# Two fields side by side in the row halves of the array, instead of two halves of one weight's columns

## The chip, the cores and the metric

The kernel runs on one core of a Trainium2 chip. The metric is its device time in microseconds. Three runs took 689.64 to 690.34 us, median 690.02 us.

## The reference

```python
# r_feature_emb: (2048, 32, 64) float32, W: (496, 64, 64) float32
PAIRS = list(combinations(range(32), 2))          # 496 pairs i < j
v_i, v_j = feature_emb[:, idx_i, :], feature_emb[:, idx_j, :]
proj = jnp.einsum('bpd,ped->bpe', v_i, W)
return proj * v_j                                 # (2048, 496, 64)
```

For each pair of fields (i, j), field i of a batch row is projected by the pair's own 64 x 64 matrix and the result is multiplied element by element with field j. The output is 2048 x 496 x 64 float32, 260 MB.

## The kernel before

The batch is worked off in 16 tiles of 128 rows. The weights stay in SBUF for the whole run (`w_turned`); `v` holds a tile's 32 fields, in two buffers. TensorE transposes pairs of neighbouring fields into `turned` (L209), eight at a time (a group), and ScalarE copies the group into `s_turned` (L261). There are 32 such windows a tile in four groups, each field once in the lower and once in the upper 64 rows; a column of zeros before the first field makes that possible.

The contraction is only 64 deep, so a matmul uses half of the array's rows, and two are issued side by side. Before the change, both belong to the same field i: the lower rows hold its weights for the even output elements, the upper rows those for the odd ones. A step (`cut_steps`) is up to 16 pairs of one field i: two matmuls of up to 512 columns, one per half, into two PSUM banks (L231). There are 42 steps a tile with 46 such pairs of matmuls; three units of PSUM (`UNITS`) are used in turn, and TensorE waits on `unit_read` of the step three before.

VectorE multiplies a step's PSUM result with the fields j and writes `out_chunk` (L333). Since even and odd elements stand in separate banks, it writes and reads SBUF with a step of two elements. Ten steps a tile (`relief`, every fourth) go another way: ScalarE copies the PSUM result (L269), and GpSimd multiplies it in SBUF (L303).

The output leaves in six chunks a tile. `out_chunk` is a ring of four slots. The SP queue waits for a chunk's last VectorE step and for GpSimd's relief steps in it (L179 to L181), and issues the store (L182). VectorE and ScalarE wait for the store four chunks before (L155) before they write a slot. At a tile's first chunk SP also issues the load of the next tile's fields (L178). All DMAs, the 20 weight loads at the start (L169) among them, are issued by SP in program order.

Of the kernel before, what the change touches and what calls it, by code (L numbers as in the profile page):

```python
# [13 lines left out]
S_RING = 4  # L14
W_PIECES = [16] * 8 + [32] * 11 + [16]
W_FIRST = 2
OUT_RING = 4
CHUNKS = 6
RELIEF_EVERY = 4
V_FIRST = 8  # L20


def cut_steps(fields, most):

    steps = []
    for i in range(fields - 7):
        left, j = fields - 1 - i, i + 1
        n = -(-left // -(-left // most))
        while left:
            size = min(n, left)  # L30
            steps.append([(i, j, size, 0)])
            j += size
            left -= size
    for members in ([fields - 7, fields - 6], [fields - 5, fields - 4, fields - 3, fields - 2]):
        at, step = 0, []
        for i in members:
            step.append((i, i + 1, fields - 1 - i, at))
            at += fields - 1 - i
        steps.append(step)
    return steps  # L40


def bilinear_interaction(nc, emb, w, out):
# [3 lines left out]
    NF = F - 1  # L47
    HD = D // 2
    steps = cut_steps(F, 2 * BANK // D)
    NS = len(steps)  # L50
    sizes = [sum(n for _, _, n, _ in step) for step in steps]
    first_pair = [sum(sizes[:t]) for t in range(NS)]

    w_first = [sum(W_PIECES[:k]) for k in range(len(W_PIECES) + 1)]

    chunks = [[] for _ in range(CHUNKS)]
    for t in range(NS):
        chunks[min(CHUNKS - 1, (first_pair[t] + sizes[t] // 2) * CHUNKS // NP)].append(t)
    chunk_of = {t: c for c, ts in enumerate(chunks) for t in ts}
    chunk_pairs = [sum(sizes[t] for t in ts) for ts in chunks]  # L60
# [6 lines left out]
    NG = F // TURNED  # L67
    needs_group = [(step[-1][0] + 1) // TURNED for step in steps]
    done_with = [max(t for t in range(NS) if steps[t][0][0] // TURNED == g) + 1 for g in range(NG)]


    first_of = {i: min(t for t in range(NS) if steps[t][0][0] == i) for i in range(NF - 7)}
    turn_after = {first_of[TURNED * g]: g + 1 for g in range(NG - 1)} | {first_of[TURNED * (NG - 1) - TURNED // 2]: NG}
# [7 lines left out]

    needs_w = [next(k for k in range(len(W_PIECES)) if w_first[k + 1] >= first_pair[t] + sizes[t]) for t in range(NS)]

    assert w_first[-1] == NP and w.shape == (P, NP * HD) and 2 * D == P and TILES % 2 == 0 and TILES >= 6
    assert NS % UNITS == 0 and 2 * CHUNKS % OUT_RING == 0 and NG == S_RING
# [4 lines left out]
    def cols(first, n):  # L90
        return slice(first * D, (first + n) * D)

    def padded(first, n):
        return cols(first + 1, n)

    def by_parity(ap):
        return ap.rearrange("p (x h) -> p h x", h=2)

    with ExitStack() as ctx:  # L99
# [5 lines left out]

        w_turned = sb("w_turned", [P, NP * HD])
        v = [sb(f"v{b}", [P, D + F * D]) for b in range(2)]
        s_turned = sb("s_turned", [P, S_RING, TURNED, P])
# [7 lines left out]
        pad_cleared = sem("pad_cleared")  # L116
# [35 lines left out]
        def chunk(b, t):  # L152
            return out_chunk[:, slot(b, chunk_of[t])]

# [8 lines left out]
        def in_chunk(t):  # L163
            first = first_pair[chunks[chunk_of[t]][0]]
            return (first_pair[t] - first) * D

        def load_w(eng, k):
            columns = slice(w_first[k] * HD, w_first[k + 1] * HD)
            eng.dma_start(w_turned[:, columns], w[:, columns]).then_inc(w_loaded[k], 16)  # L169

        @block.sync
        def _(sp):

            def tile(r, b, last=False):
                s = 2 * r + b
                for c, ts in enumerate(chunks):
                    if c == (1 if is_first(r, b) else 0) and not last:
                        sp.dma_start(v[1 - b][:, padded(0, F)], emb_rows[s + 1]).then_inc(v_loaded[1 - b], 16)  # L178
# [3 lines left out]
                    sp.dma_start(out_rows[s, :, cols(first_pair[ts[0]], chunk_pairs[c])],  # L182
                                 chunk(b, ts[0])[:, cols(0, chunk_pairs[c])]).then_inc(stored[b][c], 16)

            sp.dma_start(v[0][:, padded(0, V_FIRST)], emb_rows[0][:, cols(0, V_FIRST)]).then_inc(v_first_loaded[0], 16)
            for k in range(W_FIRST):
                load_w(sp, k)
            sp.dma_start(v[0][:, padded(V_FIRST, F - V_FIRST)],
                         emb_rows[0][:, cols(V_FIRST, F - V_FIRST)]).then_inc(v_first_loaded[1], 16)
            for k in range(W_FIRST, len(W_PIECES)):  # L190
                load_w(sp, k)
            for s in range(TILES):
                tile(s // 2, s % 2, last=s == TILES - 1)
            for own in stored:
                for done in own:
                    sp.wait_ge(done, 16 * TILES // 2)

        @block.tensor
        def _(pe):

            def turn_group(r, b, g):

                if is_first(r, b):
                    pe.wait_ge(v_first_loaded[min(g, 1)], 16)
                    if g > 0:
                        pe.wait_ge(group_kept[g - 1], 1)
                for k in range(TURNED):
                    bank, at = k * P // BANK, k * P % BANK
                    last = pe.transpose(turned[:, bank, at:at + P], v[b][:, cols(g * TURNED + k, 2)], identity[:])  # L209
                last.then_inc(group_turned[g], 1)  # L210

            def project(r, b, t, last_tile):
# [13 lines left out]
                for i, _, n, at in steps[t]:  # L226
                    pair = first_pair[t] + at
# [16 lines left out]
            pe.wait_ge(pad_cleared, 2)  # L244
# [9 lines left out]
        def _(act):  # L254

            def keep_group(r, b, g):
                s = 2 * r + b
                act.wait_ge(group_turned[g], s + 1)
                if not is_first(r, b):
                    act.wait_ge(proj_ready[done_with[g] - 1], s)  # L260
                nc.scalar.copy(s_turned[:, g].rearrange("p k x -> p (k x)"),  # L261
                               turned[:].rearrange("p h x -> p (h x)")).then_inc(group_kept[g], 1)

            def relieve(r, b, t):

                wait_chunk_free(act, r, b, chunk_of[t])
                act.wait_ge(proj_ready[t], 2 * r + b + 1)  # L267
                (_, _, n, _), = steps[t]
                nc.scalar.copy(by_parity(chunk(b, t)[:, in_chunk(t):in_chunk(t) + n * D]),  # L269
                               proj[:, t % UNITS, :, 0:n * HD]).then_inc(unit_read[t], 1)  # L270

# [16 lines left out]
        def _(pool):  # L288
# [4 lines left out]
            for b in range(2):  # L293
                nc.gpsimd.memset(v[b][:, 0:D], 0.0).then_inc(pad_cleared, 1)  # L294

            def multiply(r, b, t):
                if is_first(r, b) and t == relief[0]:
                    for part_loaded in v_first_loaded:
                        pool.wait_ge(part_loaded, 16)
                pool.wait_ge(unit_read[t], 2 * r + b + 1)  # L300
                (_, j, n, _), = steps[t]
                product = chunk(b, t)[:, in_chunk(t):in_chunk(t) + n * D]
                nc.gpsimd.tensor_tensor(product, product, v[b][:, padded(j, n)], ALU.mult).then_inc(relief_ready, 1)  # L303
# [13 lines left out]
        def _(dve):  # L317

            def super_tile(r, b):
                s = 2 * r + b  # L320
                for t in range(NS):
# [9 lines left out]
                    for _, j, n, at in steps[t]:  # L331
                        to = in_chunk(t) + at * D
                        last = nc.vector.tensor_tensor(by_parity(chunk(b, t)[:, to:to + n * D]),  # L333
                                                       proj[:, t % UNITS, :, at * HD:(at + n) * HD],
                                                       by_parity(v[b][:, padded(j, n)]), ALU.mult)
# [25 lines left out]
```

## Time and profile before

| what | value |
|---|---|
| median of three runs | 690.02 us |
| the profiled execution: its time, its span | 688.88 us, 686.8 us |
| mean granted TensorE clock, as a share of full speed | 0.959 |
| busy: TensorE, VectorE, ScalarE, GpSimd | 587.2, 458.6, 206.3, 301.8 us |
| DMA: moved, mean rate over the span | 285.16 MB, 415 GB/s |

A page is one execution on the chip. Busy time is the time an engine had an instruction in work; a DMA share is the mean busy share of the core's sixteen DMA engines, and GB/s what they moved. The chain of waits starts from the last instruction and goes back to whatever released each one. A store's time to landing runs from its issue to the last of its sixteen parts. A float32 matmul leaves two records in the trace, so 92 matmuls a tile are 184 records.

### The profile page before, as it was taken

How to read it: one execution, taken by the hardware profiler on the slowest of the kernel's cores; microseconds unless marked ns; L12 is line 12 of the kernel's file. 1: busy time of each engine (PE TensorE's matmuls, PEld its weight loads, DVE VectorE, ACT ScalarE, POOL GpSimd, SP SyncE). 2: the span in 40 equal slices, each digit the busy share in tenths (PEclk: the TensorE clock that was granted, in tenths of full speed). 3: DMA queues.
4: the chain of work that ended last, by engine and by line, in shares of the span. 5: the costliest groups of instructions: out<-in, count | busy, mean ns of one | idle time of the engine just before them, and what ended most of it. 6: DMA issues, size and time to landing. Idle time of an engine off the chain costs nothing.

```text
span 686.8 us, 8677 instructions
## 1 busy us (share of the span) xinstructions
PE 587.2 (85%) x3456; PEld 309.0 (45%) x3456; DVE 458.6 (67%) x576; ACT 206.3 (30%) x225; POOL 301.8 (44%) x168
## 2 busy tenths in 40 slices
PE   6989897998979988797998979989798988889960
PEld 3553454544444453444544435444454534445440
DVE  1857686685756767676675857857577766666860
ACT  3332232332323332232332223323132332223320
POOL 1635354353534535344453544535345454443530
PEclk9999999999999999999999999999899999999995
DMA  8999999999999999999999999999999999999994
GB/s 325 425 433 426 430 430 431 429 416 437 421 430 431 421 434 412 436 424 428 426 400 426 403 433 430 397 428 407 432 408 398 434 434 428 420 429 417 423 433 178
DMA packets 19166, 285.16 MB, mean 415 GB/s; under 512 B 2128, under 2 KB 2128, under 8 KB 4944
## 3 DMA queue, kind: packets, MB, share of 16 engines
q1 hardware_dynamic: 19152, 284.96, 98.4%
q8 instruction: 10, 0.16, 0.1%
q14 instruction: 4, 0.03, 0.0%
HBM read 24.90 MB, written 260.05 MB: 415 GB/s over the span
## 4 chain that ended last, share of the span: by engine, by line
DMA 46%; PE 37%; POOL 5%; ACT 4%; DVE 3%; issue 1%; ACTq 0%; DVEq 0%; SPq 0%
DMA out_dram<-out_chunk 46%; PE proj L231 30%; PE turned L209 7%; POOL out_chunk L303 5%; ACT out_chunk L269 3%; DVE out_chunk L333 3%; ACT s_turned L261 1%; DMA v<-emb_dram 1%; ACTq L281 0%; DVEq L99 0%; SPq L181 0%; ACTq L267 0%; DVEq L340 0%
## 5 line engine op out<-in xcount | busy, mean ns | idle before, releaser
L333 DVE TENSOR_TENSOR out_chunk<-proj,v 128x704 f32<-128x704 f32 (+11 forms) x576 | 458.6, 842 | 208.6 <-PE proj L231 122.2
L231 PE MATMUL proj<-w_turned,s_turned 64*128 64x320 f32 (+15 forms) x2944 | 521.2, 487 | 73.5 <-DVE out_chunk L333 63.4
L303 POOL TENSOR_TENSOR out_chunk<-out_chunk,v 128x640 f32<-128x640 f32 (+7 forms) x160 | 301.0, 1881 | 361.4 <-ACT out_chunk L269 361.4
L231 PEld LDWEIGHTS proj<-w_turned,s_turned 64*128 64x128 f32 x2944 | 250.1, 189 | 305.5 <-DVE out_chunk L333 132.0
L269 ACT COPY out_chunk<-proj 128x640 f32<-128x640 f32 (+7 forms) x160 | 143.2, 895 | 350.8 <-PE proj L231 230.8
L261 ACT COPY s_turned<-turned 128x1024 f32<-128x1024 f32 x64 | 64.8, 1013 | 104.5 <-PE turned L209 103.5
L209 PEld LDWEIGHTS turned<-identity,v 128*128 128x128 f32 x512 | 58.9, 148 | 51.4 <-issue 51.4
L209 PE MATMUL turned<-identity,v 128*128 128x128 f32 x512 | 74.8, 292 | 5.3 <-DMA v<-emb_dram 5.3
L261 ACT ACT_TABLE_LOAD x1 | 1.3, 1283 | 0.7 <-PEq L350 0.7
L291 POOL TENSOR_SCALAR_AFFINE_SELECT identity<-identity 128x128 f32<-128x128 f32 x1 | 0.3, 294 | 0.2 <-POOL identity L289 0.2
L289 POOL MEMSET identity<- 128x128 f32 x1 | 0.2, 205 | 0.3 <-POOLq L350 0.3
L294 POOL MEMSET v<- 128x64 f32 x2 | 0.2, 152 | 0.0
L350 POOL MEMSET const-float32-0.0<- 128x1 f32 x1 | 0.1, 99 | 0.2 <-issue 0.2
L350 POOL MEMSET const-bfloat16-1.0<- 128x1 bf16 x1 | 0.1, 102 | 0.0
L350 POOL MEMSET const-uint8-127<- 128x1 uint8 x1 | 0.1, 102 | 0.0
L350 POOL MEMSET const-float32-1.0<- 128x1 f32 x1 | 0.1, 99 | 0.0
## 6 DMA issues: line engine op xcount, KB each, us to landing
out_dram<-out_chunk SPq DMA_DIRECT2D x16, 3040.0 KB, 22.3
out_dram<-out_chunk SPq DMA_DIRECT2D x16, 2912.0 KB, 22.5
out_dram<-out_chunk SPq DMA_DIRECT2D x16, 2688.0 KB, 17.1
out_dram<-out_chunk SPq DMA_DIRECT2D x16, 2496.0 KB, 18.7
out_dram<-out_chunk SPq DMA_DIRECT2D x16, 2432.0 KB, 19.1
out_dram<-out_chunk SPq DMA_DIRECT2D x16, 2304.0 KB, 22.0
v<-emb_dram SPq DMA_DIRECT2D x15, 1024.0 KB, 20.5
w_turned<-w_dram SPq DMA_DIRECT2D x11, 512.0 KB, 11.8
```

The costliest lines, as they stand in the source:

```text
L209: last = pe.transpose(turned[:, bank, at:at + P], v[b][:, cols(g * TURNED + k, 2)], identity[:])
L231: last = pe.matmul(proj[:, t % UNITS, half, at * HD:(at + n) * HD], s_turned[rows, window // TURNED, window % TURNED, :], w_turned[rows, p ...
L261: nc.scalar.copy(s_turned[:, g].rearrange("p k x -> p (k x)"), turned[:].rearrange("p h x -> p (h x)")).then_inc(group_kept[g], 1)
L269: nc.scalar.copy(by_parity(chunk(b, t)[:, in_chunk(t):in_chunk(t) + n * D]), proj[:, t % UNITS, :, 0:n * HD]).then_inc(unit_read[t], 1)
L289: nc.gpsimd.memset(identity[:], 0.0).then_inc(identity_cleared, 1)
L291: nc.gpsimd.affine_select(out=identity[:], in_=identity[:], compare_op=ALU.not_equal, fill=1.0, base=0, pattern=[[-1, P]], channel_multipl ...
L294: nc.gpsimd.memset(v[b][:, 0:D], 0.0).then_inc(pad_cleared, 1)
L303: nc.gpsimd.tensor_tensor(product, product, v[b][:, padded(j, n)], ALU.mult).then_inc(relief_ready, 1)
L333: last = nc.vector.tensor_tensor(by_parity(chunk(b, t)[:, to:to + n * D]), proj[:, t % UNITS, :, at * HD:(at + n) * HD], by_parity(v[b][:, ...
L350: nc = bacc.Bacc("TRN2", target_bir_lowering=False, num_devices=1)
```

## The change

The upper and lower halves of the array now hold different fields. Row m stands for the fields 2m (lower rows) and 2m + 1 (upper rows); a step is row m with up to eight partner fields j. The lower matmul gives the pairs (2m, j), the upper one the pairs (2m + 1, j), each with all 64 output elements, up to 512 columns. Only the pair (2m, 2m + 1) has no upper companion (`leads`): the upper matmul begins one partner later, and in the last step, field 30 with 31, there is none. So only 16 windows are turned a tile, in two groups, and there is no column of zeros. There are 39 steps with 40 lower and 39 upper matmuls.

VectorE multiplies both halves in one instruction with the same partner fields, read twice (`unsqueeze`, `to_broadcast`), and writes two strips of the chunk that lie F - 2 - 2m pairs apart; the leading pair of a row takes an instruction of its own. Relief is the second step of each of the rows 0 to 9; GpSimd has the same two strips. The chunks are cut at rows (`CHUNK_ENDS`): 61, 110, 94, 78, 87 and 66 pairs. The weights are stored with even fields in the lower and odd fields in the upper rows; the last load is of the lower half alone. The first load of fields brings 16 fields, not 8.

```diff
-W_PIECES = [16] * 8 + [32] * 11 + [16]
+W_PIECES = [8] * 8 + [16] * 12
-RELIEF_EVERY = 4
-V_FIRST = 8
+CHUNK_ENDS = [1, 3, 5, 7, 10, 16]
+RELIEF_ROWS = 10
+V_FIRST = 16
...
-    steps = cut_steps(F, 2 * BANK // D)
+    steps = cut_steps(F, BANK // D)
...
+    def pair_of(i, j):
+        return i * (F - 1) - i * (i - 1) // 2 + j - i - 1
+    def w_even(m, j):
+        return m * F - m * m + j - 2 * m - 1
+    def w_odd(m, j):
+        return m * (F - 1) - m * m + j - 2 * m - 2
+    def leads(m, j):
+        return 1 if j == 2 * m + 1 else 0
...
-    relief = [t for t in range(NS) if t % RELIEF_EVERY == 0 and len(steps[t]) == 1]
+    relief = [t for t in range(1, NS) if len(steps[t]) == 1 and leads(*steps[t - 1][0][:2]) and steps[t][0][0] == steps[t - 1][0][0]
+              and steps[t][0][0] < RELIEF_ROWS]
...
+    turn_after = {first_of[TURNED // 2]: 1, first_of[TURNED + 2]: NG}
...
+        def product(b, t, m, j, n):
+            return both_rows(place(b, t, 2 * m, j), n, F - 2 - 2 * m)
+        def fields(b, j, n):
+            return v[b][:, cols(j, n)].unsqueeze(1).to_broadcast([P, 2, n * D])
...
-                    last = pe.transpose(turned[:, bank, at:at + P], v[b][:, cols(g * TURNED + k, 2)], identity[:])
+                    last = pe.transpose(turned[:, bank, at:at + P], v[b][:, cols(2 * (g * TURNED + k), 2)], identity[:])
...
+                        skip = leads(m, j) if half else 0
+                        if skip == n:
+                            continue
                         rows = slice(half * HALF, (half + 1) * HALF)
-                        window = i + 1 - half
-                        last = pe.matmul(proj[:, t % UNITS, half, at * HD:(at + n) * HD],
-                                         s_turned[rows, window // TURNED, window % TURNED, :],
-                                         w_turned[rows, pair * HD:(pair + n) * HD], start=True, stop=True)
+                        w_at = w_odd(m, j + skip) if half else w_even(m, j)
+                        last = pe.matmul(proj[:, t % UNITS, half, cols(at + skip, n - skip)],
+                                         s_turned[rows, m // TURNED, m % TURNED, :],
+                                         w_turned[rows, cols(w_at, n - skip)], start=True, stop=True)
...
+                nc.gpsimd.tensor_tensor(product(b, t, m, j, n), product(b, t, m, j, n), fields(b, j, n),
+                                        ALU.mult).then_inc(relief_ready, 1)
...
+                        if lead:
+                            last = nc.vector.tensor_tensor(place(b, t, 2 * m, j), proj[:, t % UNITS, 0, cols(at, 1)],
+                                                           v[b][:, cols(j, 1)], ALU.mult)
+                        if n > lead:
+                            last = nc.vector.tensor_tensor(product(b, t, m, j + lead, n - lead),
+                                                           proj[:, t % UNITS, :, cols(at + lead, n - lead)],
+                                                           fields(b, j + lead, n - lead), ALU.mult)
```

On TensorE, a tile begins so before (from the second tile on; x8 is four steps of two matmuls, one of the sixteen-pair steps stands first):

```order
L231 MATMUL proj<-w_turned,s_turned 128x512 x2
L209 MATMUL turned<-identity,v 128x128 x8
L231 MATMUL proj<-w_turned,s_turned 128x480 x8
L231 MATMUL proj<-w_turned,s_turned 128x448 x8
L231 MATMUL proj<-w_turned,s_turned 128x416 x8
L231 MATMUL proj<-w_turned,s_turned 128x384 x8
L209 MATMUL turned<-identity,v 128x128 x8
```

and so after; lower and upper matmul of a row's first step differ by the leading pair:

```order
L243 MATMUL proj<-w_turned,s_turned 128x512
L243 MATMUL proj<-w_turned,s_turned 128x448
L243 MATMUL proj<-w_turned,s_turned 128x512 x4
L243 MATMUL proj<-w_turned,s_turned 128x448 x2
L243 MATMUL proj<-w_turned,s_turned 128x512
L243 MATMUL proj<-w_turned,s_turned 128x448
L243 MATMUL proj<-w_turned,s_turned 128x512 x4
L243 MATMUL proj<-w_turned,s_turned 128x320 x2
```

The lower and upper matmuls still alternate; the transposes of the tile's own second group now stand behind its seventeenth step, and the next tile's first group behind its thirty-third.

SP's queue of one tile before, the load of the next tile's fields and six stores (elements per partition, 64 to a pair):

```order
L178 DMA v<-emb_dram 128x2048
L182 DMA out_dram<-out_chunk 128x4864
L182 DMA out_dram<-out_chunk 128x6080
L182 DMA out_dram<-out_chunk 128x4608
L182 DMA out_dram<-out_chunk 128x5824
L182 DMA out_dram<-out_chunk 128x5376
L182 DMA out_dram<-out_chunk 128x4992
```

and after:

```order
L188 DMA v<-emb_dram 128x2048
L192 DMA out_dram<-out_chunk 128x3904
L192 DMA out_dram<-out_chunk 128x7040
L192 DMA out_dram<-out_chunk 128x6016
L192 DMA out_dram<-out_chunk 128x4992
L192 DMA out_dram<-out_chunk 128x5568
L192 DMA out_dram<-out_chunk 128x4224
```

The order on SP is the same; the second store is the largest, and the first and the last are smaller than before.

## Rows read from the trace of the kernel before

**Rows 1.** The page, part 1: busy time of each engine.

```profile
span 686.8 us, 8677 instructions
...
PE 587.2 (85%) x3456; PEld 309.0 (45%) x3456; DVE 458.6 (67%) x576; ACT 206.3 (30%) x225; POOL 301.8 (44%) x168
```

**Rows 2.** The page, part 3: DMA queues.

```profile
q1 hardware_dynamic: 19152, 284.96, 98.4%
q8 instruction: 10, 0.16, 0.1%
...
HBM read 24.90 MB, written 260.05 MB: 415 GB/s over the span
```

**Rows 3.** Windows; the last three columns are TensorE clock, DMA share, GB/s.

```profile
100.00:590.00 490.00, 432.52 (x2572) 227.43 (x2568) 338.94 (x428) 151.44 (x166) 223.45 (x119) 0.97 1.00 423
668.00:676.00 8.00, 0.00 (x0) 0.00 (x0) 0.00 (x0) 0.00 (x0) 0.00 (x0) 0.51 0.96 413
676.00:681.00 5.00, 0.00 (x0) 0.00 (x0) 0.00 (x0) 0.00 (x0) 0.00 (x0) 0.50 0.15 65
681.00:686.80 5.80, 0.00 (x0) 0.00 (x0) 0.00 (x0) 0.00 (x0) 0.00 (x0) 0.50 0.05 21
```

**Rows 4.** Chain that ended last, in order: start us, us, what.

```profile
98.84 18.86 DMA out_dram<-out_chunk
...
594.04 21.09 DMA out_dram<-out_chunk
...
641.55 19.93 DMA out_dram<-out_chunk
```

**Rows 5.** The page, part 6: DMA issues, KB each, median us to landing.

```profile
out_dram<-out_chunk SPq DMA_DIRECT2D x16, 2912.0 KB, 22.5
out_dram<-out_chunk SPq DMA_DIRECT2D x16, 2688.0 KB, 17.1
out_dram<-out_chunk SPq DMA_DIRECT2D x16, 2496.0 KB, 18.7
...
out_dram<-out_chunk SPq DMA_DIRECT2D x16, 2304.0 KB, 22.0
v<-emb_dram SPq DMA_DIRECT2D x15, 1024.0 KB, 20.5
```

**Rows 6.** SP's timeline at the end, and the last store's time to landing.

```profile
662.19 5.32 SPq L182 DMA_DIRECT2D out_dram<-out_chunk  x2
...
out_dram<-out_chunk SPq DMA_DIRECT2D x1, 2496.0 KB, 19.2
```

**Rows 7.** Groups by line and form: busy us, mean ns, idle before.

```profile
L209 PE MATMUL turned<-identity,v 128*128 128x128 f32 x512 | 74.8, 292 | 5.3 <-DMA v<-emb_dram 5.3
L333 DVE TENSOR_TENSOR out_chunk<-proj,v 128x960 f32<-128x960 f32 x64 | 71.1, 1152 | 44.8 <-PE proj L231 44.8
L231 PE MATMUL proj<-w_turned,s_turned 64*128 64x416 f32 x320 | 68.2, 539 | 0.3
...
L261 ACT COPY s_turned<-turned 128x1024 f32<-128x1024 f32 x64 | 64.8, 1013 | 104.5 <-PE turned L209 103.5
...
L303 POOL TENSOR_TENSOR out_chunk<-out_chunk,v 128x1024 f32<-128x1024 f32 x16 | 38.0, 2372 | 53.5 <-ACT out_chunk L269 53.5
...
L269 ACT COPY out_chunk<-proj 128x1024 f32<-128x1024 f32 x16 | 17.4, 1086 | 52.6 <-PE proj L231 35.0 <-DMA out_dram<-out_chunk 17.7
...
L333 DVE TENSOR_TENSOR out_chunk<-proj,v 128x64 f32<-128x64 f32 x16 | 3.4, 215 | 0.0
```

**Rows 8.** SP's timeline: the first store.

```profile
19.64 0.35 SPq L182 DMA_DIRECT2D out_dram<-out_chunk  x1
```

**Rows 9.** Windows of the start.

```profile
0.00:3.00 3.00, 0.00 (x0) 0.00 (x0) 0.00 (x0) 1.28 (x1) 0.88 (x8) 1.00 0.18 57
3.00:5.00 2.00, 0.00 (x0) 0.00 (x0) 0.00 (x0) 0.00 (x0) 0.00 (x0) 1.00 0.71 220
```

More of the change, by code:

```diff
@@ L13 @@
 TURNED = 8
-S_RING = 4
-W_PIECES = [16] * 8 + [32] * 11 + [16]
+W_PIECES = [8] * 8 + [16] * 12
 W_FIRST = 2
+W_GAP = 512
 OUT_RING = 4
-CHUNKS = 6
-RELIEF_EVERY = 4
-V_FIRST = 8
+CHUNK_ENDS = [1, 3, 5, 7, 10, 16]
+CHUNKS = len(CHUNK_ENDS)
+RELIEF_ROWS = 10
+V_FIRST = 16
 def cut_steps(fields, most):
     steps = []
-    for i in range(fields - 7):
-        left, j = fields - 1 - i, i + 1
+    for m in range(fields // 2):
+        left, j = fields - 1 - 2 * m, 2 * m + 1
         n = -(-left // -(-left // most))
@@ L30, in cut_steps @@
             size = min(n, left)
-            steps.append([(i, j, size, 0)])
+            steps.append([(m, j, size, 0)])
             j += size
             left -= size
[L34 to L40, printed above, removed]
+    (m, j, n, _), = steps[-3]
+    (m_after, j_after, n_after, _), = steps[-2]
+    assert n + n_after <= most
+    return steps[:-3] + [[(m, j, n, 0), (m_after, j_after, n_after, n)]] + steps[-1:]
 def bilinear_interaction(nc, emb, w, out):
@@ L80, in bilinear_interaction @@
             later_order.append(("v", turn_after[t]))
-    needs_w = [next(k for k in range(len(W_PIECES)) if w_first[k + 1] >= first_pair[t] + sizes[t]) for t in range(NS)]
-    assert w_first[-1] == NP and w.shape == (P, NP * HD) and 2 * D == P and TILES % 2 == 0 and TILES >= 6
-    assert NS % UNITS == 0 and 2 * CHUNKS % OUT_RING == 0 and NG == S_RING
+    w_end = [max(w_even(m, j + n) for m, j, n, _ in step) for step in steps]
+    needs_w = [next(k for k in range(len(W_PIECES)) if w_first[k + 1] >= end) for end in w_end]
+    assert w_end[-1] == WP and WP - W_PIECES[-1] == w_odd(F // 2 - 1, F)
+    assert w.shape[0] == P and 2 * D == P and TILES % 2 == 0 and TILES >= 6
+    assert NS % UNITS == 0 and 2 * CHUNKS % OUT_RING == 0 and NG == 2
     assert all(chunks) and all(set(chunks[c]) - set(relief) for c in range(CHUNKS))
@@ L91, in cols, with both_rows @@
         return slice(first * D, (first + n) * D)
[L93 to L97, printed above, removed]
+    def both_rows(first, n, rows_apart):
+        return bass.AP(first.tensor, first.offset, [first.ap[0], [rows_apart * D, 2], [1, n * D]])
     with ExitStack() as ctx:
@@ L104, in sem @@
             return ctx.enter_context(nc.semaphore(name))
-        w_turned = sb("w_turned", [P, NP * HD])
-        v = [sb(f"v{b}", [P, D + F * D]) for b in range(2)]
-        s_turned = sb("s_turned", [P, S_RING, TURNED, P])
+        w_turned = sb("w_turned", [P, WP * D])
+        v = [sb(f"v{b}", [P, F * D]) for b in range(2)]
+        s_turned = sb("s_turned", [P, NG, TURNED, P])
         out_chunk = sb("out_chunk", [P, OUT_RING, OUT_PAIRS * D])
@@ L161, in wait_chunk_free, with place @@
                 eng.wait_ge(stored[pb][c + CHUNKS - OUT_RING], (pr + 1) * 16)
-        def in_chunk(t):
-            first = first_pair[chunks[chunk_of[t]][0]]
-            return (first_pair[t] - first) * D
+        def place(b, t, i, j):
+            c = chunk_of[t]
+            at = pair_of(i, j) - chunk_first[c]
+            return out_chunk[:, slot(b, c), cols(at, 1)]
+        def product(b, t, m, j, n):
+            return both_rows(place(b, t, 2 * m, j), n, F - 2 - 2 * m)
+        def fields(b, j, n):
+            return v[b][:, cols(j, n)].unsqueeze(1).to_broadcast([P, 2, n * D])
         def load_w(eng, k):
-            columns = slice(w_first[k] * HD, w_first[k + 1] * HD)
-            eng.dma_start(w_turned[:, columns], w[:, columns]).then_inc(w_loaded[k], 16)
+            rows = slice(0, HALF if k == len(W_PIECES) - 1 else P)
+            columns = cols(w_first[k], W_PIECES[k])
+            eng.dma_start(w_turned[rows, columns], w[rows, columns]).then_inc(w_loaded[k], 16)
         @block.sync
@@ L243, in _ @@
             pe.wait_ge(identity_ready, 1)
-            pe.wait_ge(pad_cleared, 2)
             super_tile(0, 0)
@@ L267, in relieve @@
                 act.wait_ge(proj_ready[t], 2 * r + b + 1)
-                (_, _, n, _), = steps[t]
-                nc.scalar.copy(by_parity(chunk(b, t)[:, in_chunk(t):in_chunk(t) + n * D]),
-                               proj[:, t % UNITS, :, 0:n * HD]).then_inc(unit_read[t], 1)
+                (m, j, n, _), = steps[t]
+                nc.scalar.copy(product(b, t, m, j, n), proj[:, t % UNITS, :, cols(0, n)]).then_inc(unit_read[t], 1)
             def super_tile(r, b, last=False):
@@ L292, in _ @@
                                     pattern=[[-1, P]], channel_multiplier=1).then_inc(identity_ready, 1)
-            for b in range(2):
-                nc.gpsimd.memset(v[b][:, 0:D], 0.0).then_inc(pad_cleared, 1)
             def multiply(r, b, t):
@@ L300, in multiply @@
                 pool.wait_ge(unit_read[t], 2 * r + b + 1)
-                (_, j, n, _), = steps[t]
-                product = chunk(b, t)[:, in_chunk(t):in_chunk(t) + n * D]
-                nc.gpsimd.tensor_tensor(product, product, v[b][:, padded(j, n)], ALU.mult).then_inc(relief_ready, 1)
+                (m, j, n, _), = steps[t]
+                nc.gpsimd.tensor_tensor(product(b, t, m, j, n), product(b, t, m, j, n), fields(b, j, n),
+                                        ALU.mult).then_inc(relief_ready, 1)
             def super_tile(r, b):
@@ L330, in super_tile @@
                     dve.wait_ge(proj_ready[t], s + 1)
[L331 to L335, printed above, removed]
+                    for m, j, n, at in steps[t]:
+                        lead = leads(m, j)
+                        if lead:
[5 more added lines that the diff above has]
+                                                           fields(b, j + lead, n - lead), ALU.mult)
                     last.then_inc(unit_read[t], 1)
@@ L350 @@
     nc = bacc.Bacc("TRN2", target_bir_lowering=False, num_devices=1)
-    pairs, width, depth = L0_rec_W.shape
-    by_parity_of_row = np.asarray(L0_rec_W).reshape(pairs, width // 2, 2, depth).transpose(2, 3, 0, 1)
-    w_turned = np.ascontiguousarray(by_parity_of_row.reshape(2 * depth, pairs * width // 2))
+    B, fields, D = r_feature_emb.shape
+    columns = [np.asarray(L0_rec_W)[[i * (fields - 1) - i * (i - 1) // 2 + j - i - 1
+                                     for i in range(parity, fields, 2) for j in range(i + 1, fields)]]
+               for parity in range(2)]
+    w_turned = np.zeros((2 * D, columns[0].shape[0] * D + W_GAP), np.float32)
+    for parity, chosen in enumerate(columns):
+        w_turned[parity * D:(parity + 1) * D, 0:chosen.shape[0] * D] = chosen.transpose(2, 0, 1).reshape(D, -1)
     arrays = {"emb_dram": np.ascontiguousarray(r_feature_emb), "w_dram": w_turned}
```

41 lines of the change are left out of this document (16 added, 25 removed).

## The prediction

> **What bounds the kernel now.** I read the page from the top. Part 1 has no engine at its limit: over 16 batch tiles TensorE is busy 587.2/16 = 36.7 us a tile, VectorE 28.7, GpSimd 18.9, ScalarE 12.9, in a span of 686.8 us, or 42.9 us a tile [rows 1]. Part 3 has the limit: the data queue fills 98.4% of sixteen DMA engines' span with 285.16 MB, nearly all of it the output (260.05 MB written) [rows 2]. The windows say the same by stretch: a DMA share of 1.00 and 423 GB/s from 100 to 590 us [rows 3]. The reader should see that the DMA share is still 0.96 from 668 to 676 us, where all five engines are idle: stores are queued, and nothing is left to compute.
>
> The next five microseconds matter more. From 676 to 681 us the rate is 65 GB/s, and from 681 to the end 21 GB/s [rows 3]. Sixteen engines at 423 GB/s move 26.4 GB/s each, so at the end one or two are working and the others have finished some 10 us earlier. A store counts as done when its last engine is done, and the ring of four slots waits for that. So the bound is the slowest DMA engine.
>
> Its pace can be read from the chain of waits, which shows when a store landed completely. The first store of a tile landed at 98.84 + 18.86 = 117.70 us in tile 2 and at 594.04 + 21.09 = 615.13 us in tile 14 [rows 4]: 497.4/12 = 41.45 us a tile. A tile is 260.05/16 = 16.25 MB written plus one 1024 KB load, 17.30 MB, a sixteenth of it 1.081 MB: 26.1 GB/s. At the end the pace differs. The store issued at 641.55 us landed at 661.48 us [rows 4]; four more stand behind it (2304, 2912, 2688 and 2496 KB, a sixteenth of them 0.666 MB [rows 5]), and the last, issued at 667.18 us (the second of the two that end at 662.19 + 5.32), took 19.2 us, to 686.4 us [rows 6]. That is 24.9 us, 26.7 GB/s, mostly with the engines idle. At that pace a tile takes 40.4 us. So while the engines work, the slowest DMA engine is about 1.0 us a tile slower, some 16 us in all. This is the one term that a change in the engines' work could touch.
>
> **The change part by part.** *Bytes and transfers.* The same 496 pairs of 256 bytes go out per batch row, in six stores a tile as before; the weights are 256 columns of pairs below and 240 above, the same 8.13 MB in twenty loads. The queue's packets stay equal in number and bytes: 0 us. Only the cut changes: stores of 61, 110, 94, 78, 87 and 66 pairs (a pair is 32 KB of a store) for 76, 95, 72, 91, 84 and 78.
>
> *The ring with a store of 110 pairs.* With 32 pairs' worth of load a tile is 528 pair equivalents, 41.45/528 = 0.0785 us each. The 110 pairs can be written when the store four before it has landed, the 78 pairs of the tile before; then 87 + 66 + 32 + 61 = 246 equivalents are queued or being filled, 19.3 us. The engines need 110 x 0.0734 us (TensorE, below) = 8.1, plus a ScalarE copy of 1.09 and a GpSimd product of 2.37 [rows 7], 11.5 us. Spare: 7.8 us. So the queue doesn't run dry: 0 us.
>
> *TensorE.* A pair of matmuls in the two row halves leaves four records; the 416-column form has 320 records in 68.2 us, 0.85 us a pair [rows 7]. Before: 46 such pairs a tile. After: 40 (79 matmuls, one upper one left out), mean 16384/40 = 410 columns, about 0.85 us: 34.0 us. Transposes fall from 32 to 16 a tile at 74.8/512 = 0.146 us: 2.3 us. Together 36.3 us for 36.7, hidden under 41.45 us of DMA, so worth 0 by itself. Were the halves not to overlap, the cover would be gone; they lie in the same rows and separate banks as before.
>
> *VectorE.* 354 pairs instead of 372, in 45 instructions instead of 36. From 1152 ns for 960 elements and 215 for 64 [rows 7]: 1.046 ns an element and 148 ns an instruction, 23.7 + 6.7 = 30.4 us a tile. Hidden; it would show above 41.45.
>
> *ScalarE and GpSimd.* Ten relief steps a tile as before, with 142 pairs for 124, and two keeps of 1.01 us for four. ScalarE: 9088 elements at 1086/1024 ns is 9.6, plus 2.0, 11.7 us. GpSimd: 9088 x 2372/1024 = 21.1 us [rows 7]. Hidden. GpSimd's new form (two strips apart, the partner strip read twice) isn't in the trace: taken at 2.32 ns an element, bounded by that and twice that (4.6), since the nearest row is a plain product of the same size.
>
> *The start.* The first load is 512 KB, not 256 KB. TensorE waits 0.26 MB / 0.42 GB/s = 0.6 us longer. That is hidden: the loads before the first store are 8.13 + 2 x 1.05 = 10.2 MB and last until about 28 us, and the first store was issued at 19.64 us [rows 8]; the new one is smaller. In the first 5 us the DMA moved 57 x 3 + 220 x 2 kB = 0.6 MB [rows 9]; longer rows could move up to 0.26 MB more there. Bounds 0 and -0.6 us; I take -0.2.
>
> *The slowest DMA engine.* This is what remains. Instructions a tile (matmul and weight load each counted): 432 + 36 + 14 + 10 = 492 before, 348 + 45 + 12 + 10 = 415 after, 16% fewer; transposed groups read and kept are halved, and no write has a stride of two elements. The rows don't say which part of the engines' work costs that engine its 16 us: bounds 0 (none that changes) and -16 us (all). I take it in proportion to the instructions, 16 x 77/492 = -2.5 us, nearer the lower bound, because instruction packets are recorded hardly at all in the queue (0.1%) [rows 2] and the mean rate with engines idle, 413 GB/s, is no better than with them working [rows 3].
>
> A page of the Trainium skill speaks against this term: SBUF — State Buffer, section "SBUF: two separate sides", says that engine ports and DMA ports are disjoint, so a compute instruction can't slow a DMA. By that rule it is 0. The trace agrees for the mean rate (423 and 413 GB/s) and not for the last engine (26.1 and 26.7 GB/s).
>
> **Sum.** The profiled execution took 688.88 us (span 686.8), 1.1 us under the median of the runs, 690.02. 688.88 - 2.5 - 0.2 = 686.2; by the median 690.02 - 2.7 = 687.3 us.
>
> **Rivals.** (1) Nothing reaches the DMA. The engines' work is off the path and the slowest engine is slow by its place. For it: DMA share 1.00 and the mean rate; against it: the two paces of the last engine. 690.02 - 0.2 = 689.8 us. (2) Most of the last engine's loss goes, since it hangs on transposes or on strided writes: 690 - 10 = 680 us, where the other fifteen, done at 676, become the bound. Against it: matmuls, which stay, are most of the instructions. (3) Slower: GpSimd's two-strip product costs twice the row's time. 42.2 us a tile is over 41.45; stores wait for it, since each of the first five chunks holds relief steps. It decides from 4.56 ns an element (41.45 us over 9088); at twice, 0.75 us x 16 = +12, 702 us. For it: the form is new; against it: the elements lie in runs of 384 or more. The change could also not do what it says only if the halves ran one after the other: 54 us a tile; the order shows them side by side, and I give that no share of its own.
>
> **How the numbers follow.** Forecast 0.50 (its own range 685.0 to 688.9), rival 1 0.32, rival 2 0.08, rival 3 and other losses 0.10. A measurement of this kernel tells 0.2%, 1.4 us. Faster: 0.46 of the forecast and rival 2, 0.54. Same: 0.04 + 0.30 = 0.34. Slower: 0.12. The range runs from 682 (part of rival 2) to 691.2 us (rival 1 with 1.4 us on top).
>
> **What would show it.** Right: DMA share 1.00 in the middle, TensorE near 36 us a tile, GpSimd near 21, a tile of the chain at 41.2 to 41.4 us, and a tail at 20 to 60 GB/s of 7 to 8 us instead of 10. Rival 1: the same 41.45 us and 10 us. Rival 2: 40.5 us and a short tail. Rival 3: a DMA share under 0.98, GpSimd busy over 35 us a tile. The prediction is wrong if the middle's rate leaves 420 to 427 GB/s, which nothing here foresees.

## The result, and the profile after

The changed kernel takes 685.62 us (median of five runs, 684.94 to 686.73), against 689.64 us (689.39 to 690.34) of the kernel before: a ratio of 0.9947, 95% interval 0.9936 to 0.9958. By the ratio that is -3.7 us where -2.7 was predicted (the two medians are 4.0 us apart). Timed once more for a later comparison it gave 0.9959 [0.9946, 0.9972], or -2.8 us; where an experiment is set against the changed kernel below, the mean, 0.9953, stands for it. The profiled execution took 684.94 us.

First the page, part 1 (busy time of each engine) and part 3 (DMA queues), of the kernel after:

```profile
span 683.1 us, 7354 instructions
...
PE 546.3 (80%) x2784; PEld 288.2 (42%) x2784; DVE 445.1 (65%) x720; ACT 180.3 (26%) x193; POOL 337.0 (49%) x166
...
q1 hardware_dynamic: 19088, 284.96, 98.6%
q8 instruction: 8, 0.13, 0.1%
...
HBM read 24.90 MB, written 260.05 MB: 417 GB/s over the span
```

Beside [rows 1], 1323 instructions are gone: 1344 of TensorE's matmuls and weight loads, 34 of ScalarE's and GpSimd's, and 89 that the rows of busy time leave out (waits and the like), with 144 more on VectorE. Only GpSimd is nearer its limit (49% for 44%), and far from it. The queue carries the same 284.96 MB, at 98.6% for 98.4% [rows 2].

The windows (their last three columns are clock, DMA share, GB/s):

```profile
0.00:3.00 3.00, 0.00 (x0) 0.00 (x0) 0.00 (x0) 1.28 (x1) 0.70 (x6) 1.00 0.37 97
3.00:5.00 2.00, 0.00 (x0) 0.00 (x0) 0.00 (x0) 0.00 (x0) 0.00 (x0) 1.00 0.85 253
100.00:590.00 490.00, 406.75 (x2086) 213.55 (x2084) 331.53 (x538) 133.22 (x143) 251.10 (x120) 0.97 1.00 427
668.00:676.00 8.00, 0.00 (x0) 0.00 (x0) 0.00 (x0) 0.00 (x0) 0.00 (x0) 0.50 0.68 292
676.00:681.00 5.00, 0.00 (x0) 0.00 (x0) 0.00 (x0) 0.00 (x0) 0.00 (x0) 0.50 0.07 28
```

The middle has the same share, 1.00, with 427 for 423 GB/s [rows 3]. From 676 to 681 us, where 65 GB/s were moved before, 28 are: about what one engine of sixteen moves (427/16 = 26.7). The whole end has moved forward: 8 x 292 kB at 427 GB/s are 5.5 us, so the other engines finish near 673.5 us, and the last one 9.6 us later.

The chain of waits (start us, us, what):

```profile
300.35 21.63 DMA out_dram<-out_chunk
...
547.20 21.66 DMA out_dram<-out_chunk
```

The same store of a tile landed at 321.98 us and, six tiles later, at 568.86 us: 41.15 us a tile, for 41.45 before [rows 4]. Over some fourteen steady tiles 0.30 us is 4 us, so the gain lies in the pace of the queue.

The groups by line and form (busy us, mean ns), and SP's first store:

```profile
L243 PE MATMUL proj<-w_turned,s_turned 64*128 64x448 f32 x960 | 288.3, 572 | 13.6 <-DVE out_chunk L344 13.2
...
L309 POOL TENSOR_TENSOR out_chunk<-out_chunk,v 128x896 f32<-128x896 f32 x80 | 166.8, 2085 | 64.1 <-ACT out_chunk L280 64.1
L344 DVE TENSOR_TENSOR out_chunk<-proj,v 128x896 f32<-128x896 f32 x144 | 156.3, 1085 | 36.8 <-PE proj L243 36.0
...
L309 POOL TENSOR_TENSOR out_chunk<-out_chunk,v 128x1024 f32<-128x1024 f32 x48 | 113.3, 2360 | 250.3 <-ACT out_chunk L280 250.3
```

```profile
15.91 0.36 SPq L192 DMA_DIRECT2D out_dram<-out_chunk  x1
```

GpSimd's product over two strips takes 2360 ns for 1024 elements, as the plain one did (2372, [rows 7]); VectorE's two strips cost what an instruction of that length cost before (1.046 x 896 + 148 = 1085). The first store is issued 3.7 us sooner than in [rows 8], which by itself proves nothing: the loads are still under way.

### The profile page after: what moved, and what is told of

Its sections match the earlier page's. It is cut to its first block, busy times and chain, and to the rows that moved or that the text cites. A ratio compares the mean times of both kernels' runs of the same rounds, so it can differ in the third digit from the quotient of the medians.

```text
span 683.1 us, 7354 instructions
## 1 busy us (share of the span) xinstructions
PE 546.3 (80%) x2784; PEld 288.2 (42%) x2784; DVE 445.1 (65%) x720; ACT 180.3 (26%) x193; POOL 337.0 (49%) x166
## 3 DMA queue, kind: packets, MB, share of 16 engines
q1 hardware_dynamic: 19088, 284.96, 98.6%
## 4 chain that ended last, share of the span: by engine, by line
DMA 64%; PE 19%; POOL 6%; DVE 5%; ACT 2%; issue 1%; DVEq 0%; POOLq 0%; SPq 0%; ACTq 0%
DMA out_dram<-out_chunk 63%; PE proj L243 17%; POOL out_chunk L309 6%; DVE out_chunk L344 4%; ACT out_chunk L280 2%; PE turned L219 2%; DVE out_chunk L341 1%; DMA v<-emb_dram 1%; ACT s_turned L272 0%; DVEq L105 0%; POOLq L319 0%; SPq L191 0%; ACTq L278 0%; DVEq L337 0%; DVEq L351 0%
## 5 line engine op out<-in xcount | busy, mean ns | idle before, releaser
L243 PE MATMUL proj<-w_turned,s_turned 64*128 64x448 f32 (+4 forms) x2528 | 514.8, 540 | 111.5 <-DVE out_chunk L344 109.7
L309 POOL TENSOR_TENSOR out_chunk<-out_chunk,v 128x896 f32<-128x896 f32 (+2 forms) x160 | 336.3, 2112 | 319.8 <-ACT out_chunk L280 319.8
L344 DVE TENSOR_TENSOR out_chunk<-proj,v 128x896 f32<-128x896 f32 (+5 forms) x464 | 418.8, 926 | 44.1 <-PE proj L243 43.1
L243 PEld LDWEIGHTS proj<-w_turned,s_turned 64*128 64x128 f32 x2528 | 260.1, 196 | 349.5 <-DVE out_chunk L344 229.3
L280 ACT COPY out_chunk<-proj 128x896 f32<-128x896 f32 (+2 forms) x160 | 146.6, 916 | 414.0 <-PE proj L243 223.7
L341 DVE TENSOR_TENSOR out_chunk<-proj,v 128x64 f32<-128x64 f32 x256 | 56.1, 219 | 175.0 <-DMA out_dram<-out_chunk 140.6
L272 ACT COPY s_turned<-turned 128x1024 f32<-128x1024 f32 x32 | 32.4, 1012 | 60.1 <-PE turned L219 60.1
L219 PE MATMUL turned<-identity,v 128*128 128x128 f32 x256 | 35.8, 284 | 5.1 <-DMA v<-emb_dram 5.1
L219 PEld LDWEIGHTS turned<-identity,v 128*128 128x128 f32 x256 | 28.1, 143 | 25.1 <-issue 25.1
## 6 DMA issues: line engine op xcount, KB each, us to landing
out_dram<-out_chunk SPq DMA_DIRECT2D x16, 2496.0 KB, 21.6
out_dram<-out_chunk SPq DMA_DIRECT2D x16, 1952.0 KB, 21.6
```

What stands on the lines that cost most here:

```text
L243: last = pe.matmul(proj[:, t % UNITS, half, cols(at + skip, n - skip)], s_turned[rows, m // TURNED, m % TURNED, :], w_turned[rows, cols(w_ ...
L280: nc.scalar.copy(product(b, t, m, j, n), proj[:, t % UNITS, :, cols(0, n)]).then_inc(unit_read[t], 1)
L309: nc.gpsimd.tensor_tensor(product(b, t, m, j, n), product(b, t, m, j, n), fields(b, j, n), ALU.mult).then_inc(relief_ready, 1)
L341: last = nc.vector.tensor_tensor(place(b, t, 2 * m, j), proj[:, t % UNITS, 0, cols(at, 1)], v[b][:, cols(j, 1)], ALU.mult)
L344: last = nc.vector.tensor_tensor(product(b, t, m, j + lead, n - lead), proj[:, t % UNITS, :, cols(at + lead, n - lead)], fields(b, j + lea ...
```

## The experiments

The theory, A: each instruction that an engine executes slows the slowest DMA engine a little. The rivals: B, the traffic of the engines in SBUF does it (what matmuls and copies read and write there, strided writes among it); C, only the cut of the stores and the longer first load helped. D came up on the way: added ScalarE copies make the relief steps come later in a tile. Ratios are to the kernel before, with 95% intervals.

**More instructions without traffic.** The changed kernel with 100 ScalarE copies of one column added to each tile, ten behind each relief step:

```diff
+            def tiny(at, last):
+                for k in range(10):
+                    done = nc.scalar.copy(scratch[:, 10 * at + k:10 * at + k + 1], identity[:, k:k + 1])
...
+                tiny(relief.index(t), t == relief[-1])
```

> The changed kernel with 100 more ScalarE copies a tile, each of one column, ten behind each relief step; they leave all other work alone. Theory A (each instruction that an engine executes costs the slowest DMA engine a little; the change took 77 of 492 a tile away and about 3.5 us): 1600 more instructions at 2.0 to 2.9 ns, +3.2 to +4.6 us, 689 to 690 us. Theory B (SBUF traffic of the engines is what costs it) and theory C (the gain comes from the DMA side alone: the cut of the stores and the larger first load): 685.6 us, within 0.7 us, as long as the ring's spare of 7.8 us covers some 2 us more a relief step.

1.0002 [0.9993, 1.0011], 689.33 us: the whole gain is gone. The group of the copies, the windows, and the chain:

```profile
L272 ACT COPY scratch<-identity 128x1 f32<-128x1 f32 x1600 | 164.2, 191 | 0.0
```

```profile
100.00:590.00 490.00, 407.45 (x2070) 216.72 (x2068) 330.03 (x537) 240.24 (x1332) 249.41 (x120) 0.95 1.00 425
668.00:676.00 8.00, 0.00 (x0) 0.00 (x0) 0.00 (x0) 0.00 (x0) 0.00 (x0) 0.53 1.01 432
676.00:681.00 5.00, 0.00 (x0) 0.00 (x0) 0.00 (x0) 0.00 (x0) 0.00 (x0) 0.50 0.45 192
```

```profile
426.33 21.79 DMA out_dram<-out_chunk
...
509.06 21.77 DMA out_dram<-out_chunk
```

ScalarE is busy 240 of 490 us, far from its limit, and the DMA share stays at 1.00, yet two tiles now take 530.83 - 448.12 = 82.71 us, 41.36 each. Against 0.9953 that is 0.0049 of 689 us, 3.4 us for 1607 more instructions, 2.1 ns each.

**Half the dose.** The same with `range(5)`.

> As the run with 100 more one-column ScalarE copies a tile, with 50: a dose. Theory A: half of the +3.7 us measured there, 687.5 us. If the cost there came from the longer relief steps rather than from the number of instructions, little is left at half: 685.6 to 686.2 us.

0.9982 [0.9974, 0.9991]: +2.0 us for 807 instructions (+1.6 against the changed kernel timed beside it), 2.0 to 2.5 ns each. The loss grows with the count.

**On another engine.** 87 copies a tile on VectorE, three behind each step that isn't relief:

```diff
+                    for k in range(3):
+                        at = 3 * plain.index(t) + k
+                        done = nc.vector.tensor_copy(scratch[:, at:at + 1], identity[:, k:k + 1])
```

> The changed kernel with 87 more one-column copies a tile on VectorE, three behind each of its 29 steps; ScalarE and GpSimd stay as they are. Theory A (any engine's instructions cost the slowest DMA engine): 1392 x 2.2 ns = +3.1 us on 685.8, 688.9 us. Theory D (the runs with more ScalarE copies were slower because the relief steps came later): 685.8 us, within 0.9 us, as long as VectorE stays under some 38 us a tile.

0.9999 [0.999, 1.0007], as expected: +3.2 us for 1407 instructions, 2.3 ns. It is not ScalarE's doing, and D, which has the loss in the relief steps, falls.

```profile
L356 DVE COPY scratch<-identity 128x1 f32<-128x1 f32 x1392 | 122.4, 143 | 0.0
```

**Much traffic, few instructions.** 20 ScalarE copies of 1024 columns a tile, SBUF to SBUF:

```diff
+                for k in range(2):
+                    done = nc.scalar.copy(scratch[:, k], w_turned[:, 0:1024])
```

> The changed kernel with 20 more ScalarE copies a tile of 1024 columns from SBUF to SBUF, two behind each relief step: 10.5 MB read and 10.5 MB written a tile more, in few instructions. Theory B: several times the traffic that the change removed (some 3 MB a tile), so well above the kernel before, over 692 us. Theory A: 320 more instructions, +0.6 to +0.9 us, 686.4 us. Theory C: 685.6 us.

0.9981 [0.9972, 0.999]: +1.9 us. B, which wanted over 692 us, is refuted; of A's own price, 441 x 2.3 ns = 1.0 us, 0.9 us is left over. That is about as much as the intervals leave open, and whether it is traffic is not settled.

```profile
L288 ACT COPY scratch<-w_turned 128x1024 f32<-128x1024 f32 x320 | 320.4, 1057 | 0.0
```

**The DMA side alone.** The kernel before with the new cuts and the longer first load:

```diff
-V_FIRST = 8
+V_FIRST = 16
+CHUNK_FIELDS = [2, 6, 10, 14, 20, 32]
...
-        chunks[min(CHUNKS - 1, (first_pair[t] + sizes[t] // 2) * CHUNKS // NP)].append(t)
+        chunks[next(c for c, end in enumerate(CHUNK_FIELDS) if steps[t][0][0] < end)].append(t)
```

> The kernel before, with the DMA side of the change alone: stores cut at 61, 110, 94, 78, 87 and 66 pairs, and a first load of 16 fields; the engines' work stays. Theory C: all of the gain, 685.6 to 686.2 us. Theories A and B: only the start, about -0.3 us, 689.3 us.

0.9997 [0.9988, 1.0006]: -0.2 us, no change within the interval (-0.8 to +0.4 us). C is refuted.

**Strided writes back.** The changed kernel, in which VectorE and ScalarE write with a step of two elements:

```diff
+        def apart(ap):
+            row = ap.ap
+            return bass.AP(ap.tensor, ap.offset, [row[0], row[1], [1, 2], [2, row[2][1] // 2]])
```

> The changed kernel with VectorE and ScalarE writing the strips with a step of two elements again, as before the change (output elements land in another order within a strip). Instructions and bytes are the same. Theory B, if the strided writes are the costly part: back towards 689 us. Theories A and C: 685.6 us within 0.7 us.

0.9959 [0.9946, 0.9973], no different from the changed kernel (0.9953, 0.4 us apart). So the stride isn't what the change gained by.

**Shorter matmuls.** From the second tile on each matmul has a quarter of its columns:

```diff
+                        done = n - skip if is_first(r, b) else -(-(n - skip) // 4)
```

> The changed kernel with the same matmuls, each of them from the second tile on with a quarter of its columns (the rest of the product is left out, PSUM keeps what stood there). TensorE streams a quarter of the weights; instructions and all other work stay. Theory A (instructions cost the slowest DMA engine some 2.4 ns each): 685.6 us, within 0.9 us. Theory B (SBUF traffic of the engines): 12 MB a tile less read, well over what the change took away, 682 us or less.

0.9968 [0.9959, 0.9977]: 1.0 us slower than the changed kernel, a little more than the 0.9 us that A allowed, where B wanted 3.6 us less. So what the matmuls read and write doesn't set the pace. The mean granted clock of the profiled run was 0.57, near the 1.2 GHz level. The DMA share and rate in the middle (the last two columns) did not gain:

```profile
100.00:590.00 490.00, 328.87 (x2078) 255.70 (x2078) 323.51 (x537) 132.09 (x143) 250.17 (x120) 0.54 1.00 425
```

**Fewer matmuls.** From the second tile on the upper matmuls are left out:

```diff
-                        if skip == n:
+                        if skip == n or (half and not is_first(r, b)):
```

> The changed kernel without the upper matmuls from the second tile on (the products of the odd fields are left out, PSUM keeps what stood there). That takes 39 x 4 = 156 records a tile away, 2340 in all. Theory A: 2340 x 2.4 ns = -5.6 us, 680 us. Theory C (nothing but the DMA side counts): 685.6 us. Theory B: half the weights' traffic gone; less than in the run with short matmuls, so 683 us or more if that one shows a gain.

1.367 [1.3653, 1.3688], 942.71 us: far off, and no test of A. The windows, and the clock of the page's forty slices:

```profile
100.00:900.00 800.00, 800.00 (x1295) 393.47 (x1294) 392.44 (x611) 149.62 (x161) 281.33 (x134) 0.50 0.70 292
```

```profile
PEclk9875555555555555555555555555555555555555
```

TensorE is busy all the time at a granted clock of 0.50 and the DMA share falls to 0.70. The lower matmuls alone, at half the clock, keep TensorE busy for longer than lower and upper together did at 0.97: 918.2 us in the run, for 546.3.

**Fewer matmul instructions, same product.** A float32 matmul leaves two records; with the operands declared float32r it leaves one. The weight loads move to GpSimd's queue:

```diff
+F32R = mybir.dt.float32r
...
-        w_turned = sb("w_turned", [P, WP * D])
+        w_turned = sb("w_turned", [P, WP * D], F32R)
...
-        s_turned = sb("s_turned", [P, NG, TURNED, P])
+        s_turned = sb("s_turned", [P, NG, TURNED, P], F32R)
```

> The changed kernel with weights and turned fields held as float32r, a rounded float32: one pass a matmul in place of two, so 79 matmul records and 79 weight loads a tile less, 2528 records in all; the columns and the banks stay. The weights are loaded by GpSimd's queue, since only it may convert on the way. Theory A (2.4 ns a record on the slowest DMA engine): 2528 x 2.4 = -6.1 us, 679 to 680 us, if the start loses nothing; up to 1 us more for a slower start. If TensorE records don't count, or the other fifteen engines are the bound: 683 us or more.

0.9937 [0.9921, 0.9952], 684.46 us with 4826 instructions: the lowest time of all, but the interval overlaps that of the changed kernel, and A's 6 us didn't come. Either A fails here, or another DMA engine now ends last. To tell these apart the 100 tiny copies were added to it (the diff of the first experiment, on this kernel):

> The float32r kernel with the 100 one-column ScalarE copies a tile. If in the float32r kernel a second DMA engine, which the instructions don't touch, has become the bound, the copies cost little: some 4 us of room are there on the one that they touch, so 684.5 to 685.5 us. Theory A with a single slow engine: +3.6 us as in the changed kernel, 688 us. Theory D: 688 us too.

0.9941 [0.9922, 0.996]: here 1607 more instructions cost nothing that the intervals show. The windows of the float32r kernel without the copies, then with them:

```profile
668.00:676.00 8.00, 0.00 (x0) 0.00 (x0) 0.00 (x0) 0.00 (x0) 0.00 (x0) 0.50 0.73 312
676.00:681.00 5.00, 0.00 (x0) 0.00 (x0) 0.00 (x0) 0.00 (x0) 0.00 (x0) 0.50 0.17 71
```

```profile
668.00:676.00 8.00, 0.00 (x0) 0.00 (x0) 0.00 (x0) 0.00 (x0) 0.00 (x0) 0.50 0.70 300
676.00:681.00 5.00, 0.00 (x0) 0.00 (x0) 0.00 (x0) 0.00 (x0) 0.00 (x0) 0.50 0.12 51
```

From 676 to 681 us two or three engines' worth of rate is left (71/26.7), with the copies about two (51/26.7), not one. So there is a second bound at about 0.994 of the kernel before, which the count doesn't move. The packets, further down, show that the engine which the count slows is not among the late ones here; why those are late stays open.

**A slow engine spared.** The last tile's last two stores as 120 and 8 rows:

```diff
+                    for rows in ([slice(0, FEW), slice(FEW, P)] if last and c in FEWER else [slice(0, P)]):
```

> The changed kernel, all of the computation kept; only in the last tile the last two stores are each made as one of 120 rows and one of 8 rows. The Trainium skill, DMA: Bandwidth & Descriptors, section "Why a DMA increments its semaphore by 16 and not by 1", says that a transfer of 120 rows runs on the lowest-numbered 15 of the 16 engines, and one of 8 rows on 8. If the slowest DMA engine is the last of the sixteen, it is relieved of a sixteenth of 153 pairs, 12 us of its work, the other engines take 0.8 us more, and the end comes with the others: 677 to 680 us. If the slowest engine is another one, 685.6 to 686.8 us. Theories B and C say nothing of this.

1.0094 [1.0079, 1.0108]: 10 us slower, which neither theory had.

```profile
668.00:676.00 8.00, 0.00 (x0) 0.00 (x0) 0.00 (x0) 0.00 (x0) 0.00 (x0) 0.50 0.88 266
676.00:681.00 5.00, 0.00 (x0) 0.00 (x0) 0.00 (x0) 0.00 (x0) 0.00 (x0) 0.50 0.68 207
681.00:686.00 5.00, 0.00 (x0) 0.00 (x0) 0.00 (x0) 0.00 (x0) 0.00 (x0) 0.50 0.28 101
```

With a share of 0.88 only 266 GB/s are moved, where 0.73 gave 312 above: packets took longer. Which engine is the slow one was not learnt, but it isn't one that the split spares: the stream of packets that ends last carries packets of the 120-row piece and of the 8-row piece of the last store.

**The changed kernel again**, beside the float32r kernel: 0.9959 [0.9946, 0.9972].

> The changed kernel once more, on the chip of these runs, as their base: 0.9947 of the kernel before, 685.6 us.

**What the packets show.** The traces hold the start, the duration and the size of every DMA packet. On one engine a packet starts 3 ns before the end of the one ahead of it, so the packets can be put together into sixteen streams, one for each engine. In every kernel one stream has packets that take longer than is usual for their size, mostly by 5 to 60 ns each. Added up over a run (store by store, for the stream with the longest additions, those under 200 ns each):

| kernel | instructions | added, us | ns an instruction |
|---|---|---|---|
| before | 8677 | 18.8 | 2.2 |
| changed; timed again | 7354 | 15.5; 14.8 | 2.1; 2.0 |
| with 100 ScalarE copies | 8961 | 18.7 | 2.1 |
| with 50 | 8161 | 16.5 | 2.0 |
| with 87 VectorE copies | 8761 | 18.7 | 2.1 |
| quarter-length matmuls | 7354 | 16.0 | 2.2 |
| float32r | 4826 | 10.3 | 2.1 |
| float32r with 100 copies | 6433 | 14.1 | 2.2 |

The stream with the next longest additions has 2.7 to 4.1 us in these kernels. The sums are estimates, since some packets can be put into the wrong stream: followed as one stream from 34 us to its end, the changed kernel's has 15.4 us, and that with 100 ScalarE copies 19.1.

In these two kernels the slowed stream is the one that ends last, and from 34 us on it stands idle for more than 30 ns in no place but two, for 0.3 us each. So it isn't held up by a late store, and its lateness lies in its packets. It goes packet by packet with the instructions, too: in the changed kernel, from 69 to 579 us, a packet is longer by 2.3 ns for each instruction that ends while it is under way (correlation 0.70, where 1 would be exact), with the copies by 2.2 ns (0.78). In the float32r kernel the stream with these additions ends with most of the others, at 672.6 us, and at 673.0 us with the copies; other engines end up to 8.5 us after it. There the copies slow it as before, and the time doesn't follow.

## Why the prediction was right

*The bound and the one term.* The slowest DMA engine sets the end, and the number of instructions sets its pace: the added copies show it on two engines and in two doses, and the packets of that engine show it in every kernel. Traffic of the matmuls, the stride, the cuts and the load are out as causes of the gain, to within about 1 us each.

*Its size.* The prediction laid all 16 us on the 492 x 16 = 7872 instructions, 2.0 ns each, and so -2.5 us. The runs have 2.0 to 2.5 ns for copies. Without the start the change gained about 3.0 us over 1323 instructions (0.0047 x 689.5 = 3.2, less 0.2), 2.3 ns each. The term was a little small: the engine's loss was some 19 us, not 16. In the float32r kernel the time doesn't follow the count: it does so only while this engine is the last.

*Why in proportion.* The prediction had bounds of 0 and -16 us and no row that said which part of the engines' work costs the last one its time. It chose the proportion, and took the lower side because instruction packets, by which an engine's instructions are fetched, are only 0.1% of the queue [rows 2]. That reason was weak: the share is of sixteen DMA engines, and if one engine had all of these packets, 0.1% would be 1.6% of its time, 11 us of 686.8. So it was in part luck that the proportion came out near.

*Is it the fetching of instructions?* By their size the instruction packets could be it. Queue rows (packets, MB, share of 16 engines) of the kernel before, 49 to 51 us, and after, 119.5 to 120.2 us:

```profile
q8 instruction: 1, 0.02, 3.2%
```

```profile
q14 instruction: 1, 0.01, 2.8%
```

0.032 x 16 x 2 us is 1.0 us of one engine for a packet of q8; 0.028 x 16 x 0.7 us is 0.31 us for one of q14. From 40 to 180 us the kernels before, after, and with tiny ScalarE copies have:

```profile
q8 instruction: 6, 0.10, 0.2%
q14 instruction: 2, 0.02, 0.0%
```

```profile
q8 instruction: 4, 0.07, 0.2%
q14 instruction: 3, 0.02, 0.0%
```

```profile
q8 instruction: 4, 0.07, 0.2%
q14 instruction: 5, 0.04, 0.1%
```

There are fewer of q8 after the change, which took instructions from TensorE, and more of q14 with the copies. Before, a q8 packet came every 140/6 = 23 us, in which TensorE executes about 245 instructions (5140 in 490 us, [rows 3]); a q14 packet is half as large, so about 120. An estimate from these rows is 0.31 us/120 = 2.6 ns for a copy, against 2.0 to 2.5 measured, and 1.0/245 = 4 ns for an instruction of TensorE; for the change that gives 1344 x 4 - 110 x 2.6 = 5.1 us where 3.0 were measured.

But next to none of these packets are on the last engine. In the streams each of them stands in a gap of its own length, so one can see whom it holds up. After 34 us the traces of the three kernels have 23 packets of q8, and none of the 23 lies in the slowed stream: they fall to one engine after another. Of the q14 packets it has two in each of the three, 0.3 us each. From 210 to 580 us the queues of these kernels have no instruction packets on record, but in the changed kernel the stream has no idle place there either. So fetching is not what slows the last engine. What it is in an instruction that makes its packets longer stays open. One rival is untested: each counted instruction leaves a record in the trace, every run here was recorded, and it may be the recording that costs the 2 ns.

The Trainium skill, Runtime: NRT & Kernel Launch, section "Instruction fetch mechanics", says that each engine's sequencer refills its instruction memory by its own DMA queue in blocks of 16 KiB, 256 instructions, and that the cost of this is mostly hidden. The packets of q8 agree with the block (0.10 MB in six), those of q14 are of 8 KiB (0.04 MB in five); and with none of q8's on the last engine, the fetch of TensorE's instructions is hidden here for the end as well. The Trainium skill, SBUF — State Buffer, section "SBUF: two separate sides", was weighed in the prediction. Its rule, by which the term is 0, agrees with shorter matmuls and strided writes; the added copies, at 2.0 to 2.5 ns each, differ from it, and the measurement decides.

*The start.* -0.2 us was taken; the cut and the load alone gave -0.2 us, between -0.8 and +0.4. In the first 5 us 0.80 MB were moved for 0.61 [rows 9]; 0.19 MB at 427 GB/s is 0.4 us, an estimate inside the bounds.

*The engines.* GpSimd 337.0/16 = 21.1 us a tile, as predicted; ScalarE 11.3 for 11.7; TensorE 34.1 for 36.3; VectorE 27.8 for 30.4. The last counts instructions that overlap once: the seven forms of its groups sum to 482.1 us, 30.1 a tile. All hidden. Rival 3 (a two-strip product twice as slow) falls by the 2360 ns. Rival 1 falls by the tile of 41.15 us, and by the copies, which cost time with no other change; rival 2 by a tile far from its 40.5 us and a tail that stayed long.

*The signs.* Three were off. TensorE took 34.1 us a tile, not near 36. The tile took 41.15 us, just under the 41.2 forecast. The tail didn't shrink to 7 or 8 us: it was 9.6. A store's slot comes free when its last part has landed, so the other engines can lead by no more than the four stores of the ring, and a faster last engine brings all of them forward. The streams fit: before the change the last engine is 12.6 us behind the middle one at 41 us and 9.7 at the end, though 18.8 us are added to its packets on the way. That the ring does it is argued, not tested.

## What to carry to other kernels

Where the DMA is the bound, look at the windows past the last instruction: if one or two engines' worth of rate trails for microseconds, the bound is the last DMA engine, not the mean rate. Then the number of instructions can cost time although no compute engine does, here 2.0 to 2.5 ns each; a hundred one-column copies a tile test that in one run. A small share of sixteen engines can be much on one, so ask on which engine the packets are before you dismiss or blame them. Expect the next-slowest engine soon behind: nearly halving TensorE's instructions brought next to nothing more.

## What the runs showed of the hardware

With only the lower 64 rows multiplying, TensorE was granted 0.50 (the 1.2 GHz level) from 100 to 900 us though busy without a pause; with both halves it had 0.97 from 100 to 590 us. Two matmuls side by side in the row halves at the higher clock thus took less time than one of them alone at the lower.

A float32r matmul leaves one record for the two of a float32 one (1520 matmul records in the run, transposes among them, for 2784); TensorE's busy time from 100 to 590 us fell from 406.75 to 301.46 us although its clock fell from 0.97 to 0.58:

```profile
100.00:590.00 490.00, 301.46 (x1134) 163.38 (x1134) 322.91 (x536) 132.13 (x143) 250.61 (x120) 0.58 1.00 425
```

One DMA engine's packets grew by 2.0 to 2.2 ns for each instruction that the page counts, in kernels of 4826 to 8961 instructions (an estimate from the packets; whether it is so without the recording isn't shown).

Two stores cut into 120 and 8 rows cost 10 us; the full store ahead of them landed 27.7 us after its issue, where stores of its size take 21.6 us in the changed kernel:

```profile
out_dram<-out_chunk SPq DMA_DIRECT2D x1, 2496.0 KB, 27.7
```

```profile
out_dram<-out_chunk SPq DMA_DIRECT2D x16, 2496.0 KB, 21.6
```
